# Two transformer layers on eight cores: the modulation vectors computed as rows in four column strips, their biases and the identity moved into other loads, and a list of steps for each engine

## The diff under test

The modulation of a set becomes one row per quarter of its outputs: `mod_row` has TensorE take the silu vector, broadcast over 32 columns, as the loaded operand and the weight as the moving one, in four strips of 32 columns of the array side by side. VectorE copies the result (with the biases of the second set added) to `modrow`; `prep` turns it by transposes against the identity, and spreads the gates over all partitions with two products against a broadcast column of the identity. The vectors `cols`, the identity and `own_head` come within the load of the first layer's first set (`first`), the biases of the second set within the load of its weights; the loads `cols`, `const` and `gates` go. The input x is laid out so that a partition's two rows lie together. The load of the row biases moves ahead of that of the query and key weights, that of the value weights behind that of the second set. Each engine gets its own list of steps in place of the shared one; below they are cut to the lines around the modulation.

```diff
+SYNC_STEPS = """
+load mod_a 0, load x 0, load x 1, load rows 0, load qk 0, load ones 0, load mod_b 0, load v 0, k_parts 0, q_parts 0,
+k_parts 1, load context 0, q_parts 1, max_row 0, load kv 0, load rows 1, load mod_a 1, load w2 0, max_row 1, max_row 2,
...
+zero_q 0, stat1 0, norm1 0, stat1 1, mod_row 0, prep 0, norm1 1, turn1 0, turn1 1, k_parts 0, ident 0, mod_row 1,
+k_parts 1, v 0, rows 0 0, rows 0 1, rows 0 2, rows 0 3, prep 1, v 1, rows 1 0, rows 1 1, rows 1 2, rows 1 3, rows 2 0,
+rows 2 1, rows 2 2, rows 2 3, rows 3 0, prep 2, rows 3 1, mod_row 3, rows 3 2, rows 3 3, prep 3, turn_u 0, rows 4 0,
+prep 4, rows 4 1, rows 4 2, turn_u 1, rows 4 3, rows 5 0, rows 5 1, rows 5 2, rows 5 3, turn_u 2, rows 6 0, rows 6 1,
...
+warm 0, warm 1, warm 2, warm 3, warm 4, warm 5, warm 6, warm 7, mod_row 0, warm 8, warm 9, warm 10, warm 11, warm 12,
+warm 13, warm 14, turn1 0, warm 15, warm 16, warm 17, warm 18, prep 0, turn1 1, warm 19, warm 20, k 0, warm 21,
+warm 22, q 0, warm 23, warm 24, k 1, warm 25, warm 26, warm 27, warm 28, mod_row 1, warm 29, q 1, v 0, prep 1,
+rows 0 0, rows 0 1, rows 0 2, rows 0 3, v 1, rows 1 0, max_row 0, rows 1 1, rows 1 2, scores 0 0, rows 1 3, scores 0 1,
+rows 2 0, scores 0 2, rows 2 1, scores 0 3, rows 2 2, max_row 1, values 0 0, rows 2 3, values 0 1, values 0 2,
+rows 3 0, prep 2, scores 1 0, rows 3 1, values 0 3, max_row 2, scores 1 1, mod_row 3, rows 3 2, scores 1 2, prep 3,
+rows 3 3, scores 1 3, turn_u 0, rows 4 0, scores 2 0, values 1 0, values 1 1, rows 4 1, max_row 3, values 1 2,
...
+rows 10 3, rows 11 0, v 3, values 8 1, rows 11 1, scores 9 0, max_row 10, mod_row 5, scores 9 1, rows 11 2, rows 11 3,
+turn_u 8, prep 5, values 9 0, rows 12 0, scores 10 0, rows 12 1, values 9 1, max_row 11, rows 12 2, rows 12 3,
...
+
+def order(text):
+    steps = [step.split() for step in text.split(",")]
     return [tuple(int(w) if w.isdigit() else w for w in step) for step in steps]
 
 
-ORDER = order()
+SYNC_ORDER = order(SYNC_STEPS)
+POOL_ORDER = order(POOL_STEPS)
+VECTOR_ORDER = order(VECTOR_STEPS)
+SCALAR_ORDER = order(SCALAR_STEPS)
+TENSOR_ORDER = order(TENSOR_STEPS)
 RUN = [0] * A0 + [A0] * (GROUPS - A0)
 
 
...
+        cols, o = first[:, o:o + KC + L * NCOL], o + KC + L * NCOL
+        ident, own_head = first[:, o:o + P], first[:, o + P:]
+        ada_b = sb("ada_b", [P, (4 * KC + 1) * D])
+        modrow = sb("modrow", [P, D])
+
         rowv = sb("rowv", [P, L, NROW, D])
         silu_c = sb("silu_c", [P, KC])
         modc = sb("modc", [P, L, 4, KC])
         colq = sb("colq", [P, L, 2, KC])
         gate = sb("gate", [P, L, 2, D])
-        const = sb("const", [P, P + HC])
-        ident, own_head = const[:, 0:P], const[:, P:]
         identb = sb("identb", [P, P], BF16)
         onesb = sb("onesb", [4, N], BF16)
...
                 if what == "x":
-                    ld(tiles1(i), a["x"].rearrange("(t p) d -> p t d", p=P)[:, TH * i:TH * (i + 1), :], (ld_x0, ld_x1)[i])
-                elif what == "cols":
-                    ld(cols, a["cols"], ld_cols)
-                elif what == "const":
-                    ld(const, a["const"], ld_const)
+                    ld(tiles1(i), a["x"][i], (ld_x0, ld_x1)[i])
                 elif what == "context":
                     ld(cxt[:, 0], a["ctxt"], ld_ctx)
                     ld(cx, a["ctx"], ld_ctx)
@@ -463,15 +486,13 @@
 
                     if i:
                         e.wait_ge(prep_full, PREP.index(("mod_a", 0)) + 1)
-                    ld(ada_a, a[f"ada_a{i}"], ld_ada[2 * i])
+                    ld(ada_a if i else first, a[f"ada_a{i}"], ld_ada[2 * i])
                 elif what == "mod_b":
                     if i:
                         e.wait_ge(prep_full, PREP.index(("mod_b", 0)) + 1)
                     ld(ada_b, a[f"ada_b{i}"], ld_ada[2 * i + 1])
                 elif what == "rows":
-                    ld(rowv[:, i], a[f"rowv{i}"][0:NROW].partition_broadcast(P), ld_rows[i])
-                elif what == "gates":
-                    ld(gate[:, i], a[f"rowv{i}"][NROW:].partition_broadcast(P), ld_gates[i])
+                    ld(rowv[:, i], a[f"rowv{i}"].partition_broadcast(P), ld_rows[i])
                 elif what == "qk":
                     ld(w_qk[:, i], a[f"qk{i}"], ld_qk[i])
                 elif what == "v":
@@ -507,7 +528,7 @@
                         to = by_half(to)[:, :, i % 2]
                     ld(to, part_of(part, k, i), stack[i if side == "k" else min(i, 2)])
 
-            for step, *i in ORDER:
+            for step, *i in SYNC_ORDER:
                 if step == "load":
...
 
+            def mod_row(k):
+                n = MODS.index(k)
+                e.wait_ge(mod_full, n + 1)
+                if PREP[k][0] == "mod_a":
+                    ins = e.tensor_copy(modrow[:, 0:P], PB[:, 0, 0:P])
+                else:
+                    ins = e.tensor_tensor(modrow, PB[:, 0, 0:D], ada_b[:, 4 * KC * D:], ALU.add)
+                ins.then_inc(mod_ready, 1)
+
             def prep(k):
                 what, i = PREP[k]
                 e.wait_ge(prep_full, k + 1)
-                if what == "mod_a" or what == "mod_b":
-
-                    at = 0 if what == "mod_a" else 2
-                    names = (("shift_a", "scale_a"), ("shift_m", "scale_m"))[at // 2]
-                    e.tensor_tensor(modc[:, i, at, :], PB[:, 0, 0:KC], col(i, names[0], 0, KC), ALU.add)
-                    ins = e.scalar_tensor_tensor(modc[:, i, at + 1, :], PB[:, 0, KC:2 * KC], 1.0, col(i, names[1], 0, KC),
-                                                 ALU.add, ALU.add)
-                    if what == "mod_a":
-                        e.tensor_scalar(colq[:, i, 0, :], col(i, "q", 0, KC), SCALE, None, ALU.mult)
-                        ins = e.tensor_scalar(colq[:, i, 1, :], col(i, "cq", 0, KC), SCALE, None, ALU.mult)
-                    else:
-                        e.wait_ge(ld_gates[i], 16)
-                        ins = e.tensor_tensor(gate[:, i], PB[:, 1, :].rearrange("p (g d) -> p g d", g=2),
-                                              gate[:, i], ALU.add)
+                turned = PB[:, 0, D:].rearrange("p (k j r) -> p k j r", k=KC, j=STRIPS)
+                if what == "mod_a":
+                    e.tensor_tensor(modc[:, i, 0, :], turned[:, 0, 0:KC, 0], col(i, "shift_a", 0, KC), ALU.add)
+                    e.scalar_tensor_tensor(modc[:, i, 1, :], turned[:, 0, KC:, 0], 1.0, col(i, "scale_a", 0, KC),
+                                           ALU.add, ALU.add)
+                    e.tensor_scalar(colq[:, i, 0, :], col(i, "q", 0, KC), SCALE, None, ALU.mult)
+                    ins = e.tensor_scalar(colq[:, i, 1, :], col(i, "cq", 0, KC), SCALE, None, ALU.mult)
+                elif what == "mod_b":
+                    e.tensor_copy(modc[:, i, 2, :], turned[:, :, 2, 0])
+                    e.tensor_scalar(modc[:, i, 3, :], turned[:, :, 3, 0], 1.0, None, ALU.add)
+                    ins = e.tensor_copy(gate[:, i], PB[:, 1, :].rearrange("p (g d) -> p g d", g=2))
                 elif what == "context":
                     ins = e.tensor_copy(cxt[:, i], PB[:, 0, 0:KC * S].rearrange("p (k s) -> p k s", k=KC))
                 else:
...
             e.memset(onesb, 1.0).then_inc(ones_ready, 1)
-            for step, *i in ORDER:
+            for step, *i in VECTOR_ORDER:
                 if step == "zero_q":
                     e.memset(qst[ROWS:].rearrange("r h n -> r (h n)").bitcast(F32), 0.0).then_inc(zero_q, 1)
                 elif step == "ident":
-                    e.wait_ge(ld_const, 16)
+                    e.wait_ge(ld_ada[0], 16)
                     e.tensor_copy(identb, ident).then_inc(consts, 1)
                 elif step == "stat1":
...
                                     modc[:, p // 2, 0, 1:2], ALU.mult, ALU.add).then_inc(t1_dve, 1)
+                elif step == "mod_row":
+                    mod_row(i[0])
                 elif step == "prep":
                     if PREP[i[0]] == ("context", 1):
...
-            e.wait_ge(ld_cols, 16)
+            e.wait_ge(ld_ada[0], 16)
             e.activation(silu_c, cols[:, 0:KC], ACT.Silu).then_inc(silu, 1)
-            for step, *i in ORDER:
+            for step, *i in SCALAR_ORDER:
                 if step == "turn1":
                     p = i[0]
...
+            def mod_row(k):
+
                 what, i = PREP[k]
                 if k:
                     e.wait_ge(prep_ready, k)
                 if k == PREP_P:
 
                     e.wait_ge(v_ready, 4)
+                e.wait_ge(silu, 1)
+                e.wait_ge(ld_ada[2 * i + (what == "mod_b")], 16)
+                w = ada_a if what == "mod_a" else ada_b[:, 0:4 * KC * D].rearrange("p (k n) -> p k n", k=KC)
+                n = w.shape[2] // STRIPS
+                for q in range(KC):
+                    for j in range(STRIPS):
+                        ins = mm(PB[j * STRIP:(j + 1) * STRIP, 0, 0:n], silu_c[:, q:q + 1].broadcast_to([P, STRIP]),
```

(84 more changed lines are left out.)

62 lines of the change are left out of this document (55 added, 7 removed).

## The computation

```python
mod = silu(t_emb) @ ada_w + ada_b                 # (4, 6 * 256)
shift_sa, scale_sa, gate_sa, shift_ff, scale_ff, gate_ff = [m[:, None, :] for m in jnp.split(mod, 6, axis=-1)]
xm1 = _ln(x) * (1 + scale_sa) + shift_sa
qkv = (xm1 @ qkv_w + qkv_b).reshape(Bx, Nx, 3, H, HD)
attn = softmax(einsum('bnhd,bmhd->bhnm', q, k) * SCALE)
sa = einsum('bhnm,bmhd->bnhd', attn, v).reshape(Bx, Nx, C) @ sa_proj_w + sa_proj_b
x = x + gate_sa * sa
# cross-attention: queries from _ln(x), keys and values from the context, 64 tokens
x = x + ca
xm3 = _ln(x) * (1 + scale_ff) + shift_ff
x = x + gate_ff * (gelu(xm3 @ fc1_w + fc1_b) @ fc2_w + fc2_b)
```

## Where the time went without the edit

| what | value |
|---|---|
| median of 3 executions | 253.2 us (252.21 to 268.3) |
| the profiled execution, its own time | 251.86 us |
| its span, slowest core (6) | 250.1 us (247.3 to 250.1 over the cores) |
| TensorE products, loads of weights | busy 223.4 us (89%), 144.2 us |
| VectorE, ScalarE, GpSimd | busy 158.4 (63%), 112.1 (45%), 66.3 us (27%) |
| chain of waits, by engine | TensorE 55%, VectorE 16%, issue 11%, GpSimd 6%, DMA 5% |
| granted TensorE clock, 12 to 18 us | 0.50 of full speed; 0.97 to 1.00 in the other stretches read |
| load of the first layer's query and key weights, issue to landing | issued at 3.62 us, 10.6 us |
| load of the first layer's second modulation set, 1 MB | issued at 8.46 us, 11.5 us |

### Profiler output for the unedited kernel

The page is one execution under the profiler, slowest core; times in us unless marked ns, Lnnn a source line. Parts: engine busy times, 40 slices in busy tenths (PEclk is TensorE's granted clock), DMA queues, the critical chain, the costliest instruction groups (busy, mean ns, idle before and its releaser), DMA issues.

```text
span 250.1 us, 4632 instructions; the slowest of 8 cores (247.3 to 250.1 us)
## 1 busy us (share of the span) xinstructions
PE 223.4 (89%) x1724; PEld 144.2 (58%) x1724; DVE 158.4 (63%) x328; ACT 112.1 (45%) x230; POOL 66.3 (27%) x137
## 2 busy tenths in 40 slices
PE   8599977996899899998998988977999999787995
PEld 3356432553445554556645867855777776454894
DVE  7512689788888669555184662239859884878620
ACT  2016205546576556664555105501826875334341
POOL 8404231105019401002700040402215450252210
PEclk9959999999999999999999999999999999999999
DMA  7874696052222100592000000720342100000000
GB/s 171 178 280 129 176 222 173 1 207 92 105 87 72 44 16 0 140 276 95 1 0 3 0 0 0 195 59 11 160 129 95 78 4 6 0 3 0 0 25 21
DMA packets 10684, 20.34 MB, mean 81 GB/s; under 512 B 1493, under 2 KB 8101, under 8 KB 9893
## 3 DMA queue, kind: packets, MB, share of 16 engines
q1 hardware_dynamic: 10661, 20.04, 27.2%
HBM read 14.12 MB, written 0.26 MB: 58 GB/s over the span
## 4 chain that ended last, share of the span: by engine, by line
PE 55%; DVE 16%; issue 11%; POOL 6%; DMA 5%; ACT 3%; SPq 3%; POOLq 0%; DVEq 0%; ACTq 0%
PE R L1027 13%; PE A L1027 12%; PE PB L1027 12%; PE OA L1027 11%; DVE nmax L772 6%; DMA const<-in_const 4%; PE MI L1027 3%; SPq L449 3%; POOL rstd L557 2%; DMA qst<-qpart 2%; PE MI L1217 1%; DVE stat L688 1%; DVE feat L748 1%; POOL w L598 1%; DVE tok L703 1%
## 5 line engine op out<-in xcount | busy, mean ns | idle before, releaser
L772 DVE TENSOR_REDUCE nmax<-R 128x1 f32<-128x512 f32 (+1 forms) x96 | 61.5, 684 | 9.7 <-PE R L1027 9.3
L975 ACT ACTIVATE ring<-A 128x512 f32<-128x512 f32 x96 | 52.0, 593 | 23.9 <-PE A L1027 21.4
L1027 PE MATMUL R<-kst,qst 128*128 128x512 bf16 (+1 forms) x128 | 31.9, 329 | 5.1 <-DVE nmax L772 3.3
L1027 PE MATMUL A<-qst,kst 128*128 128x256 bf16 (+1 forms) x256 | 30.4, 247 | 0.4
L1027 PE MATMUL OA<-ring,vaug 128*32 128x256 f32 (+1 forms) x512 | 29.2, 333 | 0.4 <-ACT ring L975 0.4
L1027 PEld LDWEIGHTS A<-qst,kst 128*128 128x128 bf16 x256 | 18.6, 98 | 11.8 <-ACT ring L975 4.1
L1027 PEld LDWEIGHTS R<-kst,qst 128*128 128x128 bf16 (+1 forms) x128 | 10.8, 98 | 20.9 <-DVE nmax L772 12.0
L608 POOL TENSOR_SCALAR mpart<-nmax 128x8 bf16<-128x8 f32 x16 | 3.2, 198 | 67.5 <-DVE nmax L772 53.5
L1027 PEld LDWEIGHTS OA<-ring,vaug 128*32 128x32 f32 x512 | 12.7, 108 | 8.8 <-issue 5.9
L1021 ACT ACTIVATE wide<-PB,cols 128x256 f32<-128x256 f32 (+1 forms) x16 | 6.7, 421 | 17.5 <-PE PB L1027 17.2
L1009 ACT ACTIVATE wide<-wide 128x512 f32<-128x512 f32 x12 | 7.6, 630 | 12.8 <-DVE wide L877 12.8
(11 more groups left out here) (188 smaller groups left out, 397.0 us busy)
## 6 DMA issues: line engine op xcount, KB each, us to landing
w<-in_w SPq DMA_DIRECT2D x4, 1024.0 KB, 6.7
kst<-kpart SPq DMA_DIRECT2D x24, 128.0 KB, 2.4
qst<-qpart SPq DMA_DIRECT2D x18, 128.0 KB, 2.6
ada_b<-in_ada_b SPq DMA_DIRECT2D x2, 1024.0 KB, 9.3
w_pqc<-in_pqc SPq DMA_DIRECT2D x2, 768.0 KB, 7.0
rowv<-in_rowv SPq DMA_DIRECT2D x2, 640.0 KB, 7.9
ada_a<-in_ada_a SPq DMA_DIRECT2D x2, 512.0 KB, 3.6
w_qk<-in_qk SPq DMA_DIRECT2D x2, 512.0 KB, 7.3
```

Of the source, the lines that this page charges most:

```text
L772: e.tensor_reduce(to, r, AX.X, ALU.max, negate=True).then_inc(s_max, 1)
L975: e.activation(ring[:, m % RING, :], A[:, m % 2, :], ACT.Exp).then_inc(exp_done, 1)
L1027: return e.matmul(o, l, r, start=start, stop=stop, skip_group_check=True)
```

## A guess before measuring

TensorE, busy for 89% of the span, was taken as the bound, with VectorE's maxima setting the rest. Start 2.2 + second sets 2.4 + first set 1.0 - copies 0.8 = 4.8 us: from 252.7 to 247.9 us, range 243.5 to 252.3.

## On the chip

The edit saved 3.9% of the run time.

The changed kernel takes 243.4 us (median of 4 executions, 243.16 to 244.09), 0.961 of the time before (95% interval 0.956 to 0.967): 9.7 us saved by this ratio. The four executions of the kernel before that stand beside it have a median of 253.8 us, and 253.2 us without the one of 268.3 us. Ratios, and all comparisons of cores at the same granted clock, leave out executions that ran slower than the rest, most of them with one die at a lower clock, while the medians in us are over all executions. The profiled execution took 243.16 us, and the spans of its cores are 236.4 to 241.3 us.

The account below looks back on a forecast made before the run.

Parts of the forecast that it names:

- The term for the lists: All engines' queues: the new lists change mostly neighbours, so 0, with 2.5 us either way.
- The second modulation set: On the chain in each layer: TensorE's 3.85 us become 2.6 us, 1.2 us saved per layer.
- 2.4 + 1.0 - 0.8: Modulation: 2.4 us from both second sets, 1.0 us from the second layer's first set, less 0.8 us for VectorE's row copies.
- The start: Identity inside the first load: second turn can begin at 11.8 us, first projection at about 13.7 us, 2.2 us saved.
- The fear that the row of the second set would wait for its 1 MB load: Ahead of the last query projection: load waits and late projection weights hold attention, about 256 us; slower by over 2% 0.07.
- What VectorE was to give back: VectorE copies a row per set, some 0.3 us each, and the turn waits for it: 0.8 us taken back.

## Review

### Why the prediction was right in its direction and too small

The change saved 9.7 us (243.4 us, ratio 0.961, interval 0.956 to 0.967). The forecast was 4.8 us, 247.9 us, and the measured time stands at the lower edge of its range of 243.5 to 252.3 us. So the direction was right, but half of the gain came from places for which the prediction had no term. It gave a gain of over 2% hardly more chance than one within 2% (0.47 and 0.46).

**The main cause.** About half of the gain is the order of the steps behind the first quarter of the kernel. With the kernel before left as it was up to its 33rd reduction of row maxima (about 58 us) and only the order changed behind it, the kernel took 247.7 us, 0.982 of the time before. The other half is the new modulation and loads together with the new order of the early steps: with these and the old order behind them the kernel took 247.6 us, 0.983. 0.982 times 0.983 is 0.965, of the 0.961 measured. At the start all three parts are needed. The 33rd reduction ends at 55.9 us in the changed kernel and at 58.25 us in the kernel before. It ends at 59.0 us with the old modulation put back, at 58.7 us with the small loads apart, at 58.3 us with the old order and at 63.8 us with the new lists alone (medians over the cores; kernels with the same start differ by up to 0.8 us there).

**Part of the gain goes through TensorE's clock,** for which the prediction had no term. In the profiled execution TensorE stood at half clock for 4.2 of the first 18 us before and for 0.9 us after (means over the cores). Over all cores and executions compared, the mean granted clock is 0.984 before and 0.994 after. Cores that were granted the same 0.986 take 248.6 us before (63 cores) and 240.6 us after (7 cores): 8.0 us. So some 1.7 of the 9.7 us came with the clock, an estimate from these spans; no experiment held it apart, and why it falls less often now stays open.

**The term for the lists failed.** The prediction said that the new lists change mostly neighbours and gave them 0, with 2.5 us either way. Behind 58 us the new order alone saved 5.9 us outside the stretch of the last modulation set (116.6 to 112.45 and 61.2 to 59.5 us, medians over the cores), and that stretch became 1.2 us longer with the old modulation, by TensorE's work that moved into it: 4.7 us in sum. Part of it can be read in the trace before. In the stretch from 58 us to the end of the first chain's cross-attention TensorE sat idle for 3.2 of 52.5 us, and 0.5 of 48.8 us afterwards. One wait there is 2.4 us long on four of the eight cores, the slowest among them:

```profile
60.38 1.26 POOL L598 TENSOR_TENSOR w<-w,gate 128x512 f32<-128x512 f32 x1
61.60 1.26 POOL L591 TENSOR_TENSOR w_pqc<-w_pqc,gate 128x512 f32<-128x512 f32 x1
```

```profile
60.51 2.50 DVE L748 TENSOR_SCALAR feat<-feat,cmv,crstd 64x256 f32<-64x256 f32 x1 [0.79 <-POOL crstd L557]
```

```profile
63.15 0.31 PE L1072 MATMUL PB<-const,feat 64*128 64x64 f32 x2 [2.43 <-DVE feat L748]
```

These are GpSimd's, VectorE's and TensorE's timelines of the kernel before. VectorE's small normalisation of the context lasts until GpSimd's two folds beside it are done, and TensorE waits. The eight reductions around it take 11.2 us or more on these four cores and 9.1 us on the four others, so this one meeting costs 2.1 us where it happens. After the change GpSimd folds elsewhere, and the same operation takes 0.4 us on all eight cores:

```profile
L775 DVE TENSOR_SCALAR feat<-feat,cmv,crstd x1: 405/405/405, 59.7 to 59.7; 64x256 f32<-64x256 f32 x1
```

The other large piece stands on every core: the stretch from the 49th to the 57th reduction, around the second normalisation, falls from 10.8 to 8.8 us. In it VectorE waited 1.25 us for GpSimd and TensorE then 0.65 us for VectorE, and neither waits in the changed kernel. Some of this is work that moved: TensorE does 1.3 us less in this stretch and 1.0 us more in the next. How the 4.7 us divide among single moves in the lists was not tried apart. The meeting also depends on more than the late lists: with only the early order, the modulation and the loads new it happened on no core. The error of the step was one of method: a changed order can't be priced at zero because its neighbours are the same. The idle time of the engines in the stretches where they wait for each other was the bound to read, 18.9 us of TensorE behind 58 us in the trace before (13.7 us are left after the change), and 2.5 us either way was too narrow for it.

**The second modulation set: the size was right, what it is worth was not.** The prediction had it fall from 3.85 to 2.6 us of TensorE's time in each layer, and the trace gives 2.6 us. But it counted each microsecond once, wherever it stood. With the old modulation in the changed kernel and its lists the time was 250.0 us, 6.6 us more, against 2.4 + 1.0 - 0.8 = 2.6 us in the sum. Of the 6.6 us, 4.4 to 5.6 us are left when cores at the same granted clock are compared; the rest is clock. At the start the 33rd reduction ends 3.1 us later with it, and in layer 1 the stretch of eight reductions around the set takes 13.3 instead of 11.5 us. On the slowest cores TensorE is idle for 0.03 and 0.2 us of that stretch, so there it is TensorE's own time that counts: one block of 3.7 us against two pieces of 1.1 and 1.3 us.

In the old order less of it arrives. The first reduction of row maxima still ends 1.9 us earlier (29.4 against 31.3 us), but by the ninth nearly all of that is gone: the value projection between them runs partly at half clock on all eight cores there (2.65 to 3.62 us, where it takes 1.89 us at full clock). In layer 1 TensorE is idle for 1.1 to 1.6 us in the stretch of the second set. 0.84 us of it, on every core, stand right ahead of the row, which starts 0.1 us after VectorE has taken the value projection out of the same buffer, PB. In the new lists more products stand between that projection and the row; the row then starts without a wait, and TensorE is idle for 0.0 to 0.6 us in the stretch. From the 9th to the 33rd reduction neither engine has much idle time to give: before the change TensorE is busy for 18.8 and VectorE for 17.7 of 20.35 us, after it for 17.6 and 17.9 of 19.75 us, so 1.2 us less of TensorE's work shorten it by 0.6 us (medians over the cores).

The Trainium skill, page "TensorEngine Tiling (Array Packing)", section Performance Considerations, describes this swap of the moving and the loaded operand for a narrow product, with column tiles, and says of its limit that the tiling speeds up TensorE but not the evacuation of its results. The trace agrees on both: records of a mean 384 ns follow each other so closely that 16 of them end in 1.08 us, while VectorE's addition that takes this row out of them takes 0.42 us. It bounds nothing here, as TensorE has other products meanwhile.

**The start.** The prediction had the first projection 2.2 us earlier, limited by the normalised rows. The median over the cores is 1.6 us earlier (14.14 against 15.70 us), and on three cores where x is there early it starts at 13.2 us; on the others x itself lands late (its first statistics start at up to 7.9 us) or the clock is halved. That the forecast came near is in part luck: 2.0 us are kept by the first reduction, but half clock at the start of the kernel before, which the prediction left out, is among what fell away. With columns and identity as loads of their own again the kernel took 246.3 us, so the merging is worth about 2.9 us here, in the new lists, with the reserve that the granted clock differs too (0.988 against 0.994 on average). The silu of the conditioning, the row of modulation and the unread products behind it all start later then. The fear that the row of the second set would wait for its 1 MB load did not come true: it starts at 23.15 us straight behind other products, with no wait for a load.

**What VectorE was to give back**, 0.8 us for the copied rows, doesn't show in the changed kernel: VectorE takes a row out in 0.26 to 0.43 us, and TensorE goes on with other products meanwhile. Its busy time as a whole is 157.2 us after and 158.4 us before.

### What to carry to other kernels

A shorter piece of work and its place in the queues are one change: price the piece in the old order and in the new one. A new piece that writes a buffer must wait until another engine has emptied it, so put other work ahead of it, or the wait eats part of the gain (0.84 us of TensorE here in the old order, nothing in the new). A long wait behind a block is not the price of the block: where TensorE is hardly ever idle, its own time is. When a diff reorders lists, read the idle time of each stretch where the engines alternate and give the order a range from that, not from the size of the moves. And before a run is called "no gain", compare the clock that its cores were granted: one projection at half clock took back most of what the start had won.

### What the runs showed of the hardware

A VectorE operation of 64 x 256 values took 2.50 us instead of 0.40 us when GpSimd ran two SBUF-to-SBUF operations of 1.26 us back to back beside it, the second of which began 1.1 us after VectorE's own start. In the kernel before, the length was 2.49 to 2.50 us on the four cores where GpSimd had begun 0.13 us ahead of VectorE, and 0.40 us on the four where it came later or not beside it. The Trainium skill, page "SBUF — State Buffer", section "SBUF: two separate sides", calls the pair of ports that both engines use an exclusive lock, held for a whole instruction by whichever engine starts first. The trace agrees that VectorE waits and is not merely slowed, as it is done 0.15 us after GpSimd's second operation has ended. How many operations it waits for differs: two on those four cores. With the changed modulation in the old order it waited for both on two cores (2.49 and 2.50 us) and for the first alone on three (1.27 to 1.38 us), with the same distance of 0.13 us at the start on four of the five.

When x lands differs by 2 us or more from core to core with the same loads in the same order: its first statistics start at 5.8 us, when VectorE has just filled a buffer, on four of the changed kernel's eight cores and as late as 7.9 us on another. Kernels with the same start agree at the 33rd reduction only within 0.8 us.

Eight products with 256 moving columns in fp32 took 1.89 us together at a granted clock of 1.00 and 3.62 us where the whole of them stood at 0.50. Over the whole kernel, cores of the kernel before took 247.0, 248.6 and 250.1 us at a mean granted clock of 0.993, 0.986 and 0.979.
